# Selector constant of the expert stage, 73 rows or 128 rows

**Profile.** The page is one execution under the profiler, slowest core; times in us unless marked ns, Lnnn a source line. Parts: engine busy times, 40 slices in busy tenths (PEclk is TensorE's granted clock), DMA queues, the critical chain, the costliest instruction groups (busy, mean ns, idle before and its releaser), DMA issues. The chain is left out here.

```text
span 1131.1 us, 23277 instructions
## 1 busy us (share of the span) xinstructions
PE 1003.2 (89%) x8884; PEld 554.6 (49%) x8884; DVE 798.4 (71%) x1352; ACT 754.6 (67%) x1381; POOL 512.3 (45%) x735
## 2 busy tenths in 40 slices
PE   4779999989387999999999979999998899998896
PEld 3223333333133888888888843333333333333575
DVE  2658777887382567766776578888887978897375
ACT  2368777777275555555555537988887888888663
POOL 4446656655142110111102325867667666755344
PEclk9699999999699999999999988999999999999999
DMA  7432221122101000000000112112021111200001
GB/s 185 149 112 80 70 63 51 55 79 61 37 14 55 15 1 2 1 1 2 1 1 1 51 43 76 30 51 68 13 77 31 51 49 33 70 11 24 22 29 48
DMA packets 47644, 51.22 MB, mean 45 GB/s; under 512 B 11730, under 2 KB 41051, under 8 KB 47020
## 3 DMA queue, kind: packets, MB, share of 16 engines
q1 hardware_dynamic: 47532, 49.72, 15.3%
HBM read 16.66 MB, written 2.64 MB: 17 GB/s over the span
## 5 line engine op out<-in xcount | busy, mean ns | idle before, releaser
L733 ACT ACTIVATE at_E<-at_Sb 128x512 f32<-128x512 f32 x832 | 445.4, 597 | 104.7 <-PE at_Sb L582 99.5
L803 DVE TENSOR_REDUCE at_mx<-at_Mb 128x2 f32<-128x1024 f32 x256 | 297.0, 1216 | 40.6 <-PE at_Mb L545 39.6
L630 PE MATMUL at_Ob<-at_E,VP 128*32 128x256 f32 (+2 forms) x2816 | 213.1, 376 | 31.4 <-ACT Oev L759 26.3
L582 PE MATMUL at_Sb<-QP,KP 64*128 64x512 bf16 (+3 forms) x1024 | 204.7, 346 | 13.7 <-ACT full_k L340 3.6
L912 POOL TENSOR_TENSOR at_E<-at_E,at_factor 128x512 f32<-128x512 f32 x128 | 162.4, 1273 | 94.6 <-ACT at_E L733 84.5
L545 PE MATMUL at_Mb<-KP,QP 62*128 62x512 bf16 (+3 forms) x1024 | 179.6, 357 | 24.5 <-DVE at_mx L803 21.4
L806 DVE TENSOR_REDUCE at_mx<-at_Mb 128x2 f32<-128x768 f32 (+1 forms) x128 | 138.0, 1086 | 59.4 <-PE at_Mb L545 58.3
L923 POOL TENSOR_SCALAR_AFFINE_SELECT at_E<-at_E 128x512 f32<-128x512 f32 x128 | 82.2, 656 | 103.5 <-ACT at_E L733 103.5
L630 PEld LDWEIGHTS at_Ob<-at_E,VP 128*32 128x32 f32 x2816 | 57.2, 108 | 133.3 <-issue 110.3
L1241 ACT ACTIVATE ex_th<-ex_z 128x512 f32<-128x512 f32 x104 | 65.7, 632 | 81.2 <-DVE ex_z L1304 79.7
L545 PEld LDWEIGHTS at_Mb<-KP,QP 62*128 62x128 bf16 x1024 | 54.3, 96 | 121.6 <-DVE at_mx L803 63.0
(11 more groups left out here) (193 smaller groups left out, 1471.9 us busy)
## 6 DMA issues: line engine op xcount, KB each, us to landing
QP<-q SPq DMA_DIRECT2D x96, 128.0 KB, 2.4
KP<-k SPq DMA_DIRECT2D x96, 128.0 KB, 2.4
ctxN<-Oev SPq DMA_DIRECT2D x16, 256.0 KB, 2.7
denB<-rdram SPq DMA_DIRECT2D x64, 64.0 KB
gates<-gates_dram SPq DMA_DIRECT2D x1, 2048.0 KB, 7.0
QP<-at_nrow SPq DMA_DIRECT2D x128, 4.0 KB
out<-x SPq DMA_DIRECT2D x8, 256.0 KB, 2.3
w_raw<-in_w SPq DMA_DIRECT2D x2, 832.0 KB, 6.0
```

The lines of the kernel that those rows point to most:

```text
L582: return pe.matmul(out[:, at:at + SEQ - q0], KP[p0:p0 + ROWS_H, b % 2, 2 * g + a, kt * P:(kt + 1) * P], QP[p0:p0 + ROWS_H, b % 2, 2 * g + ...
L630: last = pe.matmul(Ob[VW * i:VW * (i + 1), 0, q0:q1], weights_of(b, G, kt, i, q0), moving, start=(kt == 0 and q0 == 0), stop=False, skip_g ...
L733: nc.scalar.activation(dst, src, ACT.Exp).then_inc(s["s_read"], 1)
L803: v.tensor_reduce(mx[:, G % 2, :, t % 2, t // 2], src, AX.X, ALU.max).then_inc(s["m_read"], 1)
```

**Old kernel.**

| what | before |
|---|---|
| time, median of 3 runs (lowest to highest) | 1136.35 us (1130.11 to 1139.9) |
| time of the profiled execution | 1132.88 us |
| its span | 1131.1 us |
| mean granted TensorE clock | 0.961 |
| busy share PE / DVE / ACT / POOL | 89% / 71% / 67% / 45% |
| selector load issued; its copy by ScalarE starts | 279.1 us; 328.5 us |
| gathers into den and ctxN issued | 279.7 us; about 280.4 us |
| eviction L759: wait for the gather into ctxN, once | 19.1 us, ends at 301.26 us |
| reciprocal L227: wait for the gather into den, once | 18.7 us |
| gather into ctxN, median of 16, issue to landing | 2.7 us |

**Computes.**

```python
rw = jnp.zeros((T, E)).at[jnp.arange(T)[:, None], idx].add(w)
h = silu((einsum('td,edh->teh', xf, w1) + b1) * (einsum('td,edh->teh', xf, w3) + b3))
oe = einsum('teh,ehd->ted', h, w2) + b2
y = einsum('te,ted->td', rw, oe)
z = _expert(xf, sw1, sb1, sw3, sb3, sw2, sb2)
return (y + z).reshape(shape)
```

**Patch.** The host array of the selector has 128 rows in place of 73, the added ones zero, and the DMA writes all 128 partitions of the buffer in place of the first 73. The copy to `selr` still reads 73 rows.

```diff
                 if b == last_b - 1 and causal:
                     sp.wait_ge(ex["lo1"], 1)
-                    sp.dma_start(sb["w_raw"]["w1"][0:R_LOW + ALL_EXP, :], dram["sel"]).then_inc(ex["sel"], 16)
+                    sp.dma_start(sb["w_raw"]["w1"][:], dram["sel"]).then_inc(ex["sel"], 16)
...
-    sel = np.zeros((64 + ALL_EXP, HPAD), np.float32)
+    sel = np.zeros((P, HPAD), np.float32)
     unit = np.arange(ALL_EXP * HID)
     sel[unit // HID, unit] = 1.0
     sel[64 + unit // HID, unit] = 1.0
```

**Effect.** Change in run time: -1.5%.

The kernel with the 128-row load takes 1117.17 us (median of 4 runs, 1116.19 to 1120.04), beside 1133.99 us for the kernel before in the same comparison (1130.11 to 1139.9): 16.8 us less. The ratio is 0.985, with a 95% interval from 0.9816 to 0.9884.

A forecast was written before the change was run, and what follows sets the result against it. From 282.7 to 301.5 us one transfer, not an engine, was taken to bound the kernel. 16 us less stall plus 2 us of TensorE clock, 18 us off 1136.35, gave 1118 us, range 1111 to 1126 us.

The forecast's parts named there:

- The 73-row load goes at the speed of a single lane, 25 GB/s: Selector load ahead of the gathers: 474.5 KB take 19.4 us at about 25 GB/s and hold back the small gathers behind.
- The gather, not the load, is on the path: Attention output's eviction waits for the gather into ctxN; the selector's reader comes 49 us after the load's issue.
- 16 us less stall: Eviction of the attention output: gather into ctxN lands near 285.2 us instead of 301.2 us, 16 us less stall.
- nothing later could swallow the gain: After the eviction's stall: all engines stand in it, so the whole gain should reach the kernel's end.
- 2 us back from TensorE's clock: TensorE after the stall: of 2.6 us lost at granted clocks 0.50 and 0.73, say 2 us come back.
- The other side: Selector load slow for its place or source: 832 KB take 34 us, 15 us more stall, 1151 us; slower by over 1%: 0.02.

**Why the prediction was right in its main term and wrong in one.**

**The cause.** The kernel is faster because the load of the selector runs on 16 DMA engines in place of one, so that the DMAs issued behind it are no longer held back. TensorE, ScalarE, VectorE and GpSimd had nearly stood still for them: the eviction of the attention output waited 19.1 us for the gather into ctxN before the change and 2.6 us after it, and the median fell by 16.8 us. With 127 rows loaded, one row less than the changed kernel has, the wait was 32.9 us and the kernel 12.3 us slower than before. With 74 rows, one more than before, it was 9.9 us and the kernel 8.3 us faster.

**The 73-row load goes at the speed of a single lane, 25 GB/s: right.** A lane is one of the core's 16 DMA engines. During the stall the mean share of busy DMA engines was 0.06, one of 16, at 25 to 27 GB/s; with 74 rows it is 0.13 at 53 GB/s, two of 16; with 128 rows it was 0.98 (the gathers behind the load included). I wrote that the queue moved about 25 GB/s through the whole stretch; there was one burst, up to 396 GB/s at about 290 us, in which most of the gather itself moved, and the mean of the stretch was 39 GB/s. That changes nothing in the sum, since the gather still landed only when the one lane was through. 73 and 127 are prime, 74 is 2 x 37, 128 is 8 x 16, and 64 rows plus 9 rows in two loads brought the wait to 3.1 us with no padding. The Trainium skill, page DMA: Bandwidth & Descriptors, section Why a DMA increments its semaphore by 16 and not by 1, says that a DMA is spread over the largest number of engines up to 16 that divides its slowest dimension's size on both sides, and gives 128 partitions as 16 engines and 127 as one. The traces here agree where the number of lanes can be read: one with 73 and 127 rows (0.06), two with 74 (0.13), all 16 with 128 (0.98). For 64 and 9 rows only the short wait shows that the loads were fast.

**The gather, not the load, is on the path: right, and wider than I put it.** In the kernel before, the copy that reads the selector starts about 49 us after the load is issued, and it waited in no profile. What was late was what the sync engine issued next, the two gathers. When the same 73-row load was issued after the gathers, the gather was on time, but TensorE then stood 17.7 us for small row transfers of 4 KB, and the kernel took 1134.66 us against 1134.3 us. Reordering gave nothing; loading the same 73 rows as 64 and 9 made the kernel 14.7 us faster.

**16 us less stall: right.** I forecast that the gather, issued at about 280.4 us, would land 4.8 us later, the usual 2.7 us and 2.1 us for the transfer ahead of it. It landed 4.6 us after its issue, and 5.2 us in a second profile of the same kernel; the eviction waited 2.6 and 3.8 us. In the first profile the eviction started 17.0 us earlier than before the change, of which 0.9 us had been there when the load was issued: 16.1 us. I also said that nothing later could swallow the gain. At the first routing matmul of the expert stage 16.0 of the 17.0 us were left (345.2 us against 361.2 us), so this held nearly in full up to there.

**2 us back from TensorE's clock: wrong.** This step failed. Right after the long stall TensorE had run at a granted clock of 0.50 for 3.5 us and of 0.73 for 3 us. I took that as the price of a long stall, and expected a stall of 3 us to give 2 us of it back. But over the 40 us after the stall the granted clock was 0.93 before the change and 0.91 in both profiles with 128 rows. With waits of 3.8 us (128 rows, second profile) and 3.1 us (64 and 9 rows) the clock was at 0.50 within 2 us of the eviction. With the wait of 2.6 us it stayed at 1.00 there, but fell to 0.50 from 301 to 307 us.

The runs together say the same. The time lost to the clock, span times (1 - mean granted clock), averages 45.2 us in 26 runs of the kernel before and 38.7 us in 8 runs with 128 rows. Of those 45.2 us the stall itself holds, by its profile, 18.8 x (1 - 0.59) = 7.7 us, in which TensorE had next to nothing to do. Outside it 37.5 us remain, no more than the 38.7 us with 128 rows. The two averages are uncertain by about 0.8 and 1.4 us, so nothing of the 2 us can be seen, and a small part of it is not excluded. The kernel without the load kept 1.00 over these 40 us, but only its fastest run was profiled. That the short wait starts the half-clock stretch is therefore suggested and not shown.

**Why 1118 us fitted all the same.** In part by luck. The start of the sum, 1136.35 us from 3 runs, lay about 2 us above the median of all 30 runs of the kernel before, 1134.4 us, and this made up for the 2 us that did not come back. The 8 runs with 128 rows have a median of 1118.7 us, so 15.8 us less, about what the shorter stall alone gives (16.1 us in the profiles). From 1136.35 us without the clock term the sum would have been 1120.4 us, beside the new kernel's two medians of 1117.17 and 1120.93 us. The 2 us of the failed step are also smaller than what single executions differ by (1112.82 to 1123.78 us over the 8 runs with 128 rows). Part of that spread is the clock at the start of the expert stage. In the profiled execution with 128 rows it was 0.64 over 22 us, against 0.88 before the change. The stage's routing matmuls, 345.2 to 645.7 us, spanned 300.5 us against 296.5 us. That is why the two profiled spans are only 12.8 us apart where the eviction started 17.0 us earlier. The runs show no tie to the change: with the 73-row load moved behind the gathers, and so a long stall kept, the clock there was 0.62.

**The other side** that I named, 1151 us if the low rate belonged to the load for another reason than its 73 rows, did not come about. With 127 rows something close to it did: 825.5 KB on one lane gave a wait of 32.9 us and 1146.57 us.

**What to carry to other kernels.**

Look at the number of partitions of every load, even of one whose reader comes much later: 73 and 127, both prime, put it on one lane here and 74 on two, and it then delayed the DMAs issued next. Pad it to a count that divides well, as 128 here, or cut it into pieces that do, as 64 and 9; moving it behind the gathers did not help here, because a DMA behind it was again soon waited for. In a profile the sign is a flat low rate with a DMA share of 0.06, and one gather whose landing time (20.8 us) is far above the median of its line (2.7 us).

**What the runs showed of the hardware that was not expected.**

- Issuing is held up too. With 127 rows the sync engine spent 13.04 us in issuing the gather into den, which usually takes about 0.6 us, and the gather into ctxN left only at 292.3 us; with 73 rows the gather into ctxN took 8.40 us to issue. With 74 rows, on two lanes, both gathers were issued in 0.6 us each. So a load on one lane also held up the engine that feeds the queue. The lines, 73 rows and then 127 (start, length):

```profile
279.68 0.65 SPq L219 DMA_DIRECT2D den<-Oev  x1
280.37 8.40 SPq L220 DMA_DIRECT2D ctxN<-Oev  x1
```

```profile
279.23 13.04 SPq L219 DMA_DIRECT2D den<-Oev  x1
292.31 0.58 SPq L220 DMA_DIRECT2D ctxN<-Oev  x1
```

- The granted clock of TensorE was as low over the 40 us after a wait of under 4 us as after one of 19 us (0.91 and 0.93). With waits of 3.1 us (64 and 9 rows in two loads) and 3.8 us (128 rows, second profile) it was at 0.50 within 2 us of the eviction. With a wait of 2.6 us (128 rows, first profile) it fell to 0.50 only at 301 us and stayed there to 307 us, with TensorE busy throughout; in the 7 us before, TensorE had been busy for 6.71 us.
- The clock at the start of the expert stage differs from execution to execution (0.62 to 0.88 over 22 us in eight profiles), and the length of that stage goes with it: 296.5 to 296.6 us in the three profiles at 0.80 to 0.88, 298.9 to 302.5 us in the five at 0.62 to 0.77.
